# Cross-attention and routed experts on one core: another drain after the last block, and block 0 staged by halves over two queues

**Profiler page.** One profiled execution on the slowest core, in us unless ns is written; L12 is line 12 of the kernel. 1 busy time (PEld: TensorE's weight loads), 2 busy tenths in 40 slices (PEclk: granted clock), 3 DMA queues, 4 the chain that ended last, 5 costly groups with the idle time before them and its releaser, 6 DMA issues.

```text
span 638.4 us, 14145 instructions
## 1 busy us (share of the span) xinstructions
PE 522.8 (82%) x3618; PEld 397.0 (62%) x3618; DVE 462.5 (72%) x1310; ACT 340.3 (53%) x898; POOL 276.6 (43%) x300
## 2 busy tenths in 40 slices
PE   2248699999999999999999995239999999999600
PEld 1124566666767677677666662129998999999500
DVE  6038467778787878777887447878788787888577
ACT  1111266666666665766666777426665666666300
POOL 6524034455456644655422445503444444444400
PEclk9657599999999999999999997659999999999955
DMA  5134434445445453444341107444444444342097
GB/s 147 50 118 131 115 115 128 130 134 144 138 136 152 135 141 123 145 133 139 113 124 61 39 35 308 133 97 118 125 131 115 124 119 129 108 124 72 9 375 277
DMA packets 70261, 82.81 MB, mean 130 GB/s; under 512 B 19411, under 2 KB 61786, under 8 KB 70067
## 3 DMA queue, kind: packets, MB, share of 16 engines
q1 hardware_dynamic: 60067, 61.85, 33.2%
q0 software_dynamic: 7104, 17.39, 8.0%
q10 hardware_dynamic: 3024, 2.76, 1.3%
HBM read 47.67 MB, written 36.26 MB: 131 GB/s over the span
## 4 chain that ended last, share of the span: by engine, by line
PE 67%; DVE 10%; DMA 10%; issue 5%; SPq 4%; POOL 2%; ACT 1%; DVEq 0%; POOLq 0%; ACTq 0%
PE t_ps L871 12%; PE o_ps L706 9%; PE s_ps L682 8%; PE m_ps L893 7%; PE t_ps L693 6%; DVE nm L944 5%; PE s_ps L860 4%; PE m_ps L762 3%; PE m_ps L673 3%; PE o_ps L883 3%; PE m_ps L728 2%; PE m_ps L796 2%; PE m_ps L661 2%; DMA mstage<-nmt 2%; DMA xs<-rows,slotu 2%
## 5 line engine op out<-in xcount | busy, mean ns | idle before, releaser
L944 DVE TENSOR_REDUCE nm<-s_ps 128x2 f32<-128x512 f32 x256 | 170.9, 680 | 74.6 <-PE s_ps L682 74.4
L520 ACT ACTIVATE pt<-t_ps 128x512 f32<-128x512 f32 x256 | 139.0, 596 | 84.6 <-PE t_ps L693 83.2
L682 PE MATMUL s_ps<-kbd,qs 96*128 96x512 f32 x256 | 114.5, 513 | 26.8 <-DMA kbd<-stage 17.1
L488 POOL DMA_INDIRECT ys<-ysb,meta x80 | 78.8, 985 | 111.3 <-DVE ysb L1214 107.5
L693 PE MATMUL t_ps<-qs,kbd 104*128 104x256 f32 x512 | 87.1, 291 | 0.5 <-ACT pt L520 0.4
L693 PEld LDWEIGHTS t_ps<-qs,kbd 104*128 104x128 f32 x512 | 78.6, 191 | 11.4 <-ACT pt L520 2.7
L682 PEld LDWEIGHTS s_ps<-kbd,qs 96*128 96x128 f32 x256 | 49.1, 202 | 54.1 <-DVE nm L944 24.4
L871 PE MATMUL t_ps<-w_hi,xtt 128*128 x320 | 79.7, 330 | 0.0
L467 POOL DMA_INDIRECT xs<-rows,slotu x64 | 66.5, 1040 | 21.6 <-issue 17.5
L439 POOL TENSOR_SCALAR rstd<-mv 128x1 f32<-128x1 f32 x32 | 8.1, 254 | 141.9 <-DVE mv L986 93.8
L706 PE MATMUL o_ps<-pt,vt 128*32 128x256 f32 x1024 | 68.6, 385 | 0.0
(11 more groups left out here) (133 smaller groups left out, 990.9 us busy)
## 6 DMA issues: line engine op xcount, KB each, us to landing
stage<-hl SPq DMA_DIRECT2D x96, 128.0 KB
xt<-xs SPq DMA_DIRECT2D x80, 128.0 KB
yg<-ys SPq DMA_DIRECT2D x16, 512.0 KB, 5.2
qs<-stage SPq DMA_DIRECT2D x16, 384.0 KB
kbd<-stage SPq DMA_DIRECT2D x64, 96.0 KB
w_lo<-w SPq DMA_DIRECT2D x16, 352.0 KB, 7.8
w_lo<-w SPq DMA_DIRECT2D x1, 4096.0 KB, 13.2
x_all<-x SPq DMA_DIRECT2D x16, 128.0 KB, 7.4
```

Of the source, the lines that this page charges most:

```text
L488: pool.indirect_dma_start(ys, bass.IndirectOffsetOnAxis(ap=meta[:, i % LT, 1:2].bitcast(U32), axis=0), ysb[:, i % TS, :], None, bounds_che ...
L520: act.activation(pt[:, pair % PSLOTS, 2 * hh:2 * hh + 2, :].rearrange("p j n -> p (j n)"), t_ps[hh][:, :], ACT.Exp, scale=SCALE).then_inc( ...
L682: mm = pe.matmul(s_ps[hh][:, :], qs[0:QK, b % QSLOTS, g, c * P:(c + 1) * P], kbd[0:QK, b % QSLOTS, g, 2 * hh:2 * hh + 2, :].rearrange("p j ...
L944: dve.tensor_reduce(nm[:, b % 2, at:at + HG * NC + 1:HG * NC], s_ps[hh][:, :].rearrange("p (j n) -> p j n", j=2), AX.X, ALU.max, negate=Tr ...
```

**Timings so far.**

- median of 3 runs: 639.45 us (639.08 to 643.0)
- the profiled execution: 640.26 us, span 638.4 us
- first scores matmul (L682): 39.39 us
- first expert matmul (L871): 426.44 us
- TensorE busy: 522.8 us (82%)
- VectorE, ScalarE, GpSimd busy: 462.5, 340.3, 276.6 us

**Reference program.**

```python
# x, ctx: 16 blocks of 128 x 256 (channels x positions), float32
# 1. cross-attention: H = 16 heads of 8 channels
q = rotary(Wq @ layernorm(x) + bq); k = rotary(Wk @ ctx + bk); v = Wv @ ctx + bv
x = x + Wm @ (softmax(q.T k / sqrt(8)) applied to v) + bm
# 2. routed feed-forward: 16 experts, top 4, hidden width 176
z = layernorm(x)                       # rows of 256, 2048 of them
scores = sigmoid(z @ gate_w.T) + gate_b
weights, indices = top_k(scores, 4); weights /= weights.sum(-1)
shared = (silu(z @ w1s) * (z @ w3s)) @ w2s
routed = sum over the 4 of weight * (silu((z @ w1[e]) * (z @ w3[e])) @ w2[e])
return x + shared + routed
```

**Patch.**

- The twelve small weights come packed in three arrays, and the first loads are shared between SP's queue and ScalarE's.
- Block 0 is rotated and split by halves, the keys' first, and staged by two queues. Of the key slots only slot 0 is zeroed at the start; the others, and the ones in the key slots, come behind the first loads.
- The pad rows are written once, in step 1, by one DMA of 16 x 128 rows to the beginning of every expert's region; the tiles end where the expert's rows end. No pads are written behind the plan.
- The steps end at `B + 1`; the rest of blocks 14 and 15 is written out in a hand-made order with PSUM banks and a row buffer (`rows_end`) of their own.
- VectorE makes half of the w13 splits alone, in steps 16 and 17. w2 comes in four loads, and its low parts are made during the first 16 tiles, in which ScalarE takes `y` in VectorE's place.

```diff
-STEPS = range(-3, B + 4)
+STEPS = range(-3, B + 2)
+STAGE_HIGH = ((0, 0), (0, 1), (1, 0), (1, 2))
+STAGE_LOW = ((0, 2), (1, 1))
...
 def stage_split(b):
-    sp.wait_ge(high_ready, b + 1)
-    sp.wait_ge(rot_step, 4 * b + 4)
-    for i, split in ((0, (0, 0, 1)), (1, (0, 1, 0))):
-        for term, part in enumerate(split):
-            sp.dma_start(stage[s, i, :, term], hl[:, i, part, :].bitcast(F32)).then_inc(staged[s], 16)
+    sp.wait_ge(high_ready if b else high_first, b + 1)
+    for i, term in STAGE_HIGH:
+        if b or i == 1:
+            sp.dma_start(stage[s, i, :, term], hl[:, i, 0, :].bitcast(F32)).then_inc(staged[s], 16)
+    sp.wait_ge(rot_step if b else rot_first, 4 * b + 4)
+    for i, term in STAGE_LOW:
+        if b or i == 1:
+            sp.dma_start(stage[s, i, :, term], hl[:, i, 1, :].bitcast(F32)).then_inc(staged[s], 16)
...
-load_x(0)
-load_ctx(0)
-for dst, src in SMALL:
-    sp.dma_start(dst[:], src).then_inc(w_loaded, 16)
+sp.dma_start(ctx_sb[:, 0, :], ctx[0]).then_inc(ctx_loaded[0], 16)
+sp.dma_start(wqk_sb[:].rearrange("p i c n -> p (i c n)"), wqk).then_inc(w_loaded, 16)
 for b in (1, 2): load_x(b); load_ctx(b)
-sp.wait_ge(fill_done, 4); sp.wait_ge(zero_done, 2)   # then the key ones
 for t in STEPS:
     ...
+    if t == -1:
+        sp.wait_ge(fill_done, 3)
+        sp.wait_ge(zero_done, 3)
+        for q in range(0, QSLOTS, 2):
+            for j in range(HJ): key_ones(q, j)
+    if t == 1:
+        sp.wait_ge(pad_ready, 1)
+        sp.dma_start(xs.rearrange("(e c) r -> c e r", e=E)[0:P], rows[:, 0, 0:1, :].to_broadcast([P, E, ROW]))\
+            .then_inc(pad_stored, 16)
...
-pad(sp, PAD_SP, pad_stored)          # and the others on ACT and POOL
-sp.wait_ge(pad_stored, 16 * (E - len(PAD_POOL)))
-sp.wait_ge(pad_stored_p, 16 * len(PAD_POOL))
 @ gpsimd
-for q in (0, 1):
-    pool.memset(kbd[:, q].rearrange("p g j n -> p (g j n)").bitcast(F32), 0.0).then_inc(fill_done, 1)
-pool.memset(rows[:], 1.0).then_inc(fill_done, 1)
-pool.memset(vt[:], 1.0).then_inc(fill_done, 1)
+pool.memset(kbd[:, 0].rearrange("p g j n -> p (g j n)").bitcast(F32), 0.0).then_inc(fill_done, 1)
...
+if t == -2:
+    pool.wait_ge(sign_done, 1)
+    rotary_first(1, rot_first); rotary_first(0, rot_step)
+    low_first(1, rot_first, high_first); low_first(0, rot_step, high_ready)
+    pool.memset(pt[:, 0:2], 1.0).then_inc(fill_done, 1)
+    pool.memset(vt[:], 1.0).then_inc(fill_done, 1)
 @ scalar
+act.dma_start(x_all[:, 0, :], x[0]).then_inc(x_loaded[0], 16)
+act.dma_start(wa_sb[:], wa).then_inc(w_loaded, 16)
+act.dma_start(wb_sb[:, 0:2 * N], wb[:, 0:2 * N]).then_inc(enc_loaded, 16)
+act.dma_start(wb_sb[:, 2 * N:], wb[:, 2 * N:]).then_inc(wb_loaded, 16)
...
+def stage_first():      # ScalarE's queue: the queries' three stores
 @ vector, norm2_apply
-if b >= 2:
+if 2 <= b < B - 1:
     dve.wait_ge(xs_stored[b % 2], 64 * (b // 2))
...
+# behind the steps, VectorE (the other engines likewise):
+norm2_apply(B - 2)
+for half in range(2):
+    normalise(B - 1, half, 0); normalise(B - 1, half, 1)
+low_w13(8), low_w13(9)
+residual(B - 1); norm2(B - 1, 0); norm2(B - 1, 1)
+share(B - 2, 0); route(B - 2, 0); share(B - 2, 1); route(B - 2, 1); route(B - 2, 2)
+norm2_apply(B - 1)
+route(B - 2, 3..7); low_w13(10), low_w13(11); slots(B - 2, 0..3)
+route(B - 1, 0..2), share(B - 1, 0..1), route(B - 1, 3..7), slots(B - 1, 0..3)
```

More of the change, by code:

```diff
@@ L38 @@
 ROW = N + 2
-PAD_SP, PAD_ACT, PAD_POOL = range(0, 7), range(7, 12), range(12, 16)
-W13_EARLY = {0: (0, 1), 1: (1, 2), 2: (2, 3), 3: (3, 5), 5: (5, 6), 7: (6, 7)}
-W13_MID = 12
+W13_FIRST, W13_OWN = 4, 8
+W2_PARTS = 4
+W2_EACH = E // W2_PARTS
 TS = 8
@@ L58 @@
 C_P, C_TOK, C_PAD, C_SIGN, C_POW, C_W = 304, 305, 309, 310, 311, 312
+A_CST, A_BQK, A_BM, A_GB = 0, C_W, C_W + 4, C_W + 5
+A_W = A_GB + E
+SG = E + 2 * HID
+B_ENC, B_SG, B_2S = 0, 2 * N, 2 * N + 2 * SG
+B_V = B_2S + 2 * N
+B_BV, B_M, B_W = B_V + P, B_V + 2 * P, B_V + 3 * P
 def constants():
@@ L75, in constants, with build @@
     return c
-def build(nc, x, ctx, wq2, wk2, bqk, wv, bv, enc, wm, bm, gate_b, wsg, w2s, w13, w2, cst, out):
+def build(nc, x, ctx, wa, wqk, wb, w13, w2, out):
     with ExitStack() as stack:
@@ L193, in build @@
         w_loaded = sem("w_loaded")
+        enc_loaded = sem("enc_loaded")
+        wb_loaded = sem("wb_loaded")
         w13_loaded = sem("w13_loaded")
-        w2_loaded = sem("w2_loaded")
+        w2_loaded = [sem(f"w2_loaded{i}") for i in range(W2_PARTS)]
+        w13_own = sem("w13_own")
         w13_high = sem("w13_high")
@@ L301, in uses, with rows_of, xot_ps, gate_ps @@
             return i * (16 // slots) + 16 * (k // slots)
[L303 to L308, removed]
+        def rows_of(b):
+            return rows_end if b == B - 1 else rows[:, b % 2]
+        def xot_ps(b, half):
+            return s_ps[0] if b == B - 1 and half == 0 else m_ps[1]
+        def gate_ps(b):
+            return s_ps[B - 1 - b] if b >= B - 2 else m_ps[0]
+        def rank_ps(b):
+            return t_ps[b - B + 2] if b >= B - 2 else m_ps[0]
+        def sht_ps(b):
+            return o_ps[0] if b == B - 2 else m_ps[1]
+        def shared_ps(b):
+            return o_ps[1] if b == B - 2 else m_ps[0]
         block = stack.enter_context(nc.Block())
@@ L363, in _, with key_ones @@
                 load_ctx(b)
[L365 to L372, removed]
+            ones = pt[0:2, 0:2].rearrange("p s j n -> p (s j) n")
+            def key_ones(q, j):
+                r = QK + 2 * j
+                sp.dma_start(kbd[r:r + 2, q:q + 2, :, j, :].rearrange("p q g n -> p (q g) n").bitcast(F32), ones)\
+                    .then_inc(keyones, 16)
             for t in STEPS:
@@ L383, in _ @@
                     load_ctx(t + 4)
+                if t == -1:
+                    sp.wait_ge(fill_done, 3)
+                    sp.wait_ge(zero_done, 3)
+                    for q in range(0, QSLOTS, 2):
+                        for j in range(HJ):
+                            key_ones(q, j)
+                if t == 1:
+                    sp.wait_ge(pad_ready, 1)
+                    sp.dma_start(xs.rearrange("(e c) r -> c e r", e=E)[0:P], rows[:, 0, 0:1, :].to_broadcast([P, E, ROW]))\
+                        .then_inc(pad_stored, 16)
                 if live(t):
@@ L387, in _ @@
             sp.wait_ge(t_ready, 16 * B)
-            sp.wait_ge(pv_done, HG * B)
-            sp.dma_start(w2_lo[:].rearrange("p c e n -> p (c e n)").bitcast(F32), w2.rearrange("p c e n -> p (c e n)")).then_inc(w2_loaded, 16)
-            pad(sp, PAD_SP, pad_stored)
+            for a in range(W2_PARTS):
+                es = slice(a * W2_EACH, (a + 1) * W2_EACH)
+                sp.dma_start(w2_lo[:, :, es, :].rearrange("p c e n -> p c (e n)").bitcast(F32),
+                             w2[:, :, es, :].rearrange("p c e n -> p c (e n)")).then_inc(w2_loaded[a], 16)
             for i in range(2):
                 sp.wait_ge(xs_stored[i], 64 * (B // 2))
-            sp.wait_ge(pad_stored, 16 * (E - len(PAD_POOL)))
-            sp.wait_ge(pad_stored_p, 16 * len(PAD_POOL))
             sp.wait_ge(plan_done, 1)
@@ L480, in _ @@
                     scatter(t - 4)
-            pad(pool, PAD_POOL, pad_stored_p)
+            normal(B - 1, ln2_step, ln2_rstd)
+            repeat(B - 2)
+            repeat(B - 1)
+            scatter(B - 2)
+            scatter(B - 1)
             for i in range(TILES):
@@ L499, in take_ab, with high_part @@
                                    bias=bqk_sb[:, 2 * i + r:2 * i + r + 1]).then_inc(ab_taken, 1)
+            def high_part(i, step, done):
+                act.wait_ge(step, 3)
+                act.activation(hl[:, i, 0, :], rot[:, i], ACT.Copy).then_inc(done, 1)
+            def stage_first():
+                act.wait_ge(high_ready, 1)
+                for i, term in STAGE_HIGH:
+                    if i == 0:
+                        act.dma_start(stage[0, i, :, term], hl[:, i, 0, :].bitcast(F32)).then_inc(staged[0], 16)
+                act.wait_ge(rot_step, 4)
+                act.dma_start(stage[0, 0, :, 2], hl[:, 0, 1, :].bitcast(F32)).then_inc(staged[0], 16)
             def high(b):
                 act.wait_ge(rot_step, 4 * b + 3)
-                if b >= 1:
-                    act.wait_ge(staged[(b - 1) % 2], 96 * ((b - 1) // 2 + 1))
+                act.wait_ge(staged[(b - 1) % 2], 96 * ((b - 1) // 2 + 1))
                 act.activation(hl[:, :, 0, :], rot[:], ACT.Copy).then_inc(high_ready, 1)
@@ L584, in _ @@
                         gate(t - 4)
-                    if p == 4 and live(t + 2):
+                    if p == 4 and t == -2:
+                        high_part(1, rot_first, high_first)
+                        high_part(0, rot_step, high_ready)
+                        stage_first()
+                    elif p == 4 and live(t + 2):
                         high(t + 2)
@@ L590, in _ @@
                         take_sht(t - 4)
[L591 to L598, removed]
+            take_xo(B - 1, 1)
+            take_x2t(B - 2)
```

(207 more changed lines are left out.)

184 lines of the change are left out of this document (100 added, 84 removed).

**Predicted.** TensorE's waits in the start and the drain were taken to bound the kernel where the change acts. 639.45 - 10 (start) + 3 (fill) - 4 - 9 (drain) + 2 (given back) = 621.5 us, range 613 to 629 us.

**Effect.** Run time went down by 1.1%.

| | before | changed |
|---|---|---|
| median of 4 runs each | 640.77 us | 634.05 us (632.13 to 634.35) |
| ratio | | 0.9889 (95% interval 0.985 to 0.9927) |
| profiled execution: span | 638.4 us | 632.1 us |

The forecast was 621.5 us, with a range of 613 to 629. The kernel is faster, but by a little over a third of what was forecast. The two profiled executions show where. Each row is a moment in the trace, in us; the last column is the changed kernel's time less the kernel before's, so that a negative number is a lead. The maxima are the largest scores of each row, which VectorE reduces (`nm`, turned into `nmt`) and SP stores to DRAM (`mstage`), from where they are loaded back beside the queries.

The account below looks back on a forecast made before the run.

Parts of the forecast that it names:

- The start: Until the first scores matmul at 39.39 us: packed loads, earlier key rotation and two queues take off 10 us.
- the two queues: Staging of block 0's halves in the start: two queues that begin with the first half save about 3 us.
- The fill: Pad rows stored in step 1, on the queue carrying the next block's maxima: +3 us.
- part of a queue: In the fill: part of a queue of 2.1 MB stands in front of the maxima store, +3 us.
- The drain: Until the first expert matmul at 426.44 us: -4 us normalisation, -9 us pads, 1 us given back by weight splits and serial tail.
- Block 15 no longer waiting for the row scatters: In the drain: with a buffer of its own, block 15's normalisation runs near 392 instead of 396.15 us, -4 us.
- The pads: In the drain: without sixteen pad stores, the plan and last scatter remain at 5 to 6 us, -9 us.
- The expert tiles: First sixteen tiles, where VectorE also subtracts the w2 halves: gives back 1 us.
- The last stage: The last combination at the kernel's end: keeps its work, forecast at 0.

**Why the forecast was wrong: the pad rows cost the fill 7 us, not 3.**

The main cause of the measured outcome, 6.7 us instead of 18, is that the pad rows are now one store of 2.1 MB in step 1, in the fill (from block 0's first maximum to block 3's). It used up the whole gain of the start. Block 0's first maximum came 7.5 us sooner and block 3's 0.15 us later than before the change. With that one store moved to step 16 the fill took 53.1 us instead of 60.3, and the kernel 626.22 us (0.9745 of the kernel before) instead of 634.05 (0.9889).

- **The start, forecast at -10 us, gave -7.5.** The mechanism was right in the main: with packed loads the last one on the chain landed at 6.47 us, where the constants had landed at 10.97, and the halves of block 0 were rotated keys first. The last store of block 0 was issued at 18.49 us against 25.81. But it did not land faster, as the two queues were to bring about: 7.60 us against 7.84. And a cost was missed: GpSimd's addition of the keys' half took 4.26 us instead of 0.73, beside VectorE's zeroing of key slot 1. With the zeroing one step later the addition took 0.73 us, and block 0's first maximum came 20.6 us after its beginning instead of 22.8 to 23.4. The Trainium skill, "SBUF — State Buffer", section "Who interferes with whom", says that GpSimd's port is the second pair of VectorE's, that certain VectorE operations, casts among them, can take that pair for their whole length and block GpSimd, and that the engine which issues first has it. The same section says that a VectorE instruction with at most one input in SBUF, outside the modes that use both port pairs, does not contend with GpSimd, and a zeroing has no input. The trace agrees in that the two engines hold each other up: with the zeroing gone, the cast behind it took 0.74 us instead of 0.16 beside a GpSimd operation. But the addition took 4.26 us only where the zeroing ran beside it, and the casts were in both kernels.
- **The fill, forecast at +3 us, cost 7.7.** (60.3 us against 52.6.) This is the term that was mis-sized, and with it the forecast fails. I counted the pad store as "part of a queue" in front of the maxima. It keeps all 16 DMA engines busy (share 1.04 from 75 to 80 us, 334 GB/s). The issue of the load behind it took 6.36 us, the maxima of block 1 went out 5.4 us after they were ready, and they landed in 5.44 us instead of 4.60. The store accounts for nearly all of it: without it the fill returned to about its old length (53.1 against 52.6 us). Nor was it the order in one queue: issued by ScalarE at nearly the same moment (71.16 us against 70.60), the store left the kernel at 633.33 us, with the maxima landing in 7.64 us. The loss is final, because from block 4 on both kernels take the same 20.4 us per block, with TensorE busy for 215 of the 220 us from 120 to 340.
- **The drain, forecast at -12 us net, gave -10.6**, from the last exponential to the first expert activation (48.0 to 37.4 us). The size was nearly right by luck: the two terms behind it missed in opposite directions. Block 15 no longer waiting for the row scatters was to be worth 4 us. The stretch from the last exponential to the slots of block 15 shrank by 7.5 us (25.3 to 17.8), more by the new order than by the wait: with the wait put back, the slots came only 2.9 us later in that stretch, and the kernel took 633.74 us against 634.05, no loss. The pads were to be worth 9 us, with 5 to 6 us left for the plan and the last scatter. The stretch from the slots to the first tile's address shrank by only 3.6 us, to 12.2 us. It goes through the scatters of blocks 14 and 15, which GpSimd issues one every 1.27 us, and the last of which took 4.24 us to issue and landed at 410.89 us; with the wait put back that one took 0.96 us and the stretch 8.9 us. One pad store put there, as soon as the slots are known, lengthened the drain by 1.5 us. What the sixteen stores of the kernel before cost by themselves, at addresses read from the plan (SP's seven issues alone spread over 8.43 us), was not measured.
- **The expert tiles, forecast at +1 us, cost +1.9** (169.25 to 171.13 us from the first activation to the last). 0.4 us of that is in the first 16 tiles, where VectorE subtracts the w2 halves. The rest is spread over the other tiles, and its cause stays open.
- **The last stage, forecast at 0, took 1.8 us longer** in the profiled execution, though its code is unchanged. It is one execution against one; the five experiments took 0.9 to 1.7 us longer there than the kernel before. In both kernels the 16 DMA engines are full there (shares of 1.00 to 1.03), at 357 to 360 GB/s in the changed kernel from 600 to 620 us and at 382 to 392 GB/s in the kernel before from 610 to 630 us. The cause stays open.

The sum of the trace: -7.5 (start) + 7.7 (fill) + 0.5 (from there to the last exponential) - 10.6 (drain) + 1.9 (tiles) + 1.8 (last stage) is the span's -6.3 us, up to rounding.

**What to carry to other kernels.**

Work taken off one stretch is not gone. Ask what is on the chain where it is put, and what its whole transfer is in DMA time there: 2.1 MB was hidden in step 16 (the kernel before has a DMA share of 0.13 from 340 to 380 us), cost 1.5 us in the drain, but 7.2 us in a fill where the next block's scores wait for a small store. A second queue did not shield the small store from the large one (a fill of 58.9 us against 60.3). When a wait or a row of stores is removed, look for what ends last behind it: here the last row scatter landed at 410.9 us without the wait and at 411.0 us with it.

**What the runs showed of the hardware that was not expected.**

- A GpSimd addition that began 0.14 us before a zeroing of 3.47 us on VectorE took 4.26 us instead of 0.73, in all five kernels with that order, and 0.73 us in the one without. Two more zeroings of the same size, at 22.10 and 26.37 us of the changed kernel, did not slow the GpSimd operations that ran inside them (1.26 to 1.27 us for twice the width). The first zeroing had a cast directly behind it, the other two had none, which may be the difference; it was not tried.
- The last scatter that GpSimd issued took 4.24 us instead of 0.96 in five kernels and 0.96 us in one, though in each the same four subtractions of VectorE began 0.12 to 0.13 us after it. The cause stays open.
- A DMA issue on SP's queue, 0.61 us in the kernel before, took 6.36 us behind a store of 2.1 MB on the same queue, and 2.66 us with that store on the other queue.
